# Four graph layers with layer norms: one over the standard deviation by a power on GpSimd, and another order of the first loads and projections

## The edit

- The logarithm and exponential on ScalarE, the Newton step on VectorE and VectorE's addition of epsilon go. GpSimd adds epsilon and raises the sum to the power -0.5, a tensor of exponents. GpSimd's program takes these at places between its other work.
- The adjacency matrix and the broadcast rows are issued once x has landed.
- In layer 0, half 1 of h is transposed ahead of the values of half 0, which are now projected ahead of the keys and queries of half 1; VectorE writes mask 0 between the two query halves.
- TensorE waits for the weights of layers 1 to 3 behind layer 0 and no longer ahead of it, and VectorE prepares them at chunk 3 and no longer at chunk 0 (`PREPARE_AT`).

```diff
-PREPARE_AT = 1
+PREPARE_AT = 3
...
                 sp.dma_start(xin[:, cs], a["x"][:, cs]).then_inc(S[f"x_in{i}"], 16)
+            sp.wait_ge(S["x_in1"], 16)
             for c in range(T):
                 sp.dma_start(edge[:, c, :].bitcast(I32), a["adjT"][c * P:(c + 1) * P, :]).then_inc(adjT_in[c], 16)
...
+            def inverse_deviation(i):
+
+                ts = slice(i * T // 2, (i + 1) * T // 2)
+                isds[0] += 1
+                pool.wait_ge(S["var_ready"], isds[0])
+                link(pool.tensor_scalar(rstd[:, ts], mv[:, ts, 1], LN_EPS, None, ALU.add))
+                pool.tensor_tensor(rstd[:, ts], rstd[:, ts], minus_half[:, ts],
+                                   ALU.pow).then_inc(S["isd_ready"], 1)
...
+            for i in range(2):
+                inverse_deviation(i)
 
             pool.wait_ge(S["hT_psum"], 2)
...
+                if m in (O0_AT // 2 - 1, CHUNKS0 - 2):
+                    inverse_deviation(0)
                 if m % T and m < CHUNKS0 - 1:
...
+            for i in range(2):
+                inverse_deviation(1)
             pool.wait_ge(S["s0_ready"], UNITS0)
+            pool.wait_ge(S["h_ready"], 4)
             for c in range(T):
                 if c == 1:
+                    for i in range(2):
+                        inverse_deviation(i)
                     pool.wait_ge(S["h_ready"], 6)
...
-            pool.wait_ge(S["h_ready"], 6)
             pool.tensor_tensor(blocks(xs[:]), blocks(xs[:]), repeat(rows[:, BO2, :], T),
                                ALU.add).then_inc(S["biased"], 1)
+            for i in range(2):
+                inverse_deviation(i)
...
+            def first_projections():
+
+                values = acc[:].rearrange("p i c -> p (i c)")
+                h_transposed(0, 0, slot[2])
+                pe.wait_ge(S["weights0_in"], 2 * 16)
                 for i in range(NH):
+                    project_T(0, slot[0], wT[:, WK, :], i).then_inc(S["k_psum"], 1)
+                    project_T(0, slot[1], wT[:, WQ, :], i).then_inc(S["q_psum"], 1)
+                    if i == 0:
+                        h_transposed(0, 1, slot[2])
+                    last = project_rows(values, hT, wT[:, WV, :], i)
+                last.then_inc(S["v_psum"], 1)
...
-            queries_keys(0)
+            first_projections()
+            layer0()
             pe.wait_ge(S["weights_in"], n_weights)
-            layer0()
             layer1()
...
-                act.wait_ge(S["var_ready"], isds[0])
-                link(go(lnv[:, ts], veps[:, ts], ACT.Ln))
-                go(isd[:, ts], lnv[:, ts], ACT.Exp, scale=-0.5).then_inc(S["isd_ready"], 1)
...
+            act.wait_ge(S["x_in1"], 16)
             act.dma_start(rows[:].rearrange("p r c -> p (r c)"),
                           a["rows"].broadcast_to((P, (A3_DST + 1) * P))).then_inc(S["rows_in"], 16)
...
                 v.wait_ge(S["isd_ready"], isds[0])
-                link(v.tensor_tensor(nwt[:, cs], isd[:, cs], isd[:, cs], ALU.mult))
-                link(v.scalar_tensor_tensor(out=nwt[:, cs], in0=nwt[:, cs], scalar=-0.5, in1=veps[:, cs],
-                                            op0=ALU.mult, op1=ALU.mult))
-                link(v.scalar_tensor_tensor(out=rstd[:, cs], in0=nwt[:, cs], scalar=1.5, in1=isd[:, cs],
-                                            op0=ALU.add, op1=ALU.mult))
...
+                    if n == PREPARE_AT:
                         prepare_weights()
                         softplus_start()
...
-            for i in range(NH):
-                queries0(i)
+            queries0(0)
             layer0_mask(0)
+            queries0(1)
             values(0)
             layer0()
```

More of the change, by code:

```diff
@@ L224, in build @@
         mv = sb("mv", [P, T, 2])
-        veps, lnv, isd, nwt, rstd = (sb(n, [P, T]) for n in ("veps", "lnv", "isd", "nwt", "rstd"))
+        rstd, minus_half = (sb(n, [P, T]) for n in ("rstd", "minus_half"))
         dmax1 = sb("dmax1", [P, 2])
@@ L330, in _ @@
         def _(pool):
[L331 to L334, removed]
+            link = Links(pool, S["pool_link"])
+            isds = [0]
+            def inverse_deviation(i):
[5 more added lines that the diff above has]
+                                   ALU.pow).then_inc(S["isd_ready"], 1)
+            link(pool.memset(ident[:], 0.0))
+            link(pool.affine_select(out=ident[:], in_=ident[:], compare_op=ALU.not_equal, fill=1.0, base=0,
+                                    pattern=[[-1, P]], channel_multiplier=1))
+            pool.memset(minus_half[:], -0.5)
             pool.memset(ones[:], 1.0)
@@ L337, in _ @@
             pool.memset(pick_k[:].bitcast(F32), 0.0)
-            pool.memset(pick_q[:].bitcast(F32), 0.0).then_inc(S["pool_link"], 1)
-            pool.wait_ge(S["pool_link"], 3)
+            link(pool.memset(pick_q[:].bitcast(F32), 0.0))
             pool.tensor_copy(identB[:], ident[:])
@@ L343, in _ @@
             last.then_inc(S["consts"], 1)
+            for i in range(2):
+                inverse_deviation(i)
             pool.wait_ge(S["hT_psum"], 2)
-            pool.tensor_scalar(hn[:], hn[:], 0.0, None, ALU.max).then_inc(S["pool_link"], 1)
-            pool.wait_ge(S["pool_link"], 4)
+            link(pool.tensor_scalar(hn[:], hn[:], 0.0, None, ALU.max))
             pool.wait_ge(S["rows_in"], 16)
@@ L462, in stack_heads, with queries_keys @@
                     mm(dst, flat[:, 0:P], parts[:, 1, cs], start=False, stop=True).then_inc(S["stack_psum"], 1)
-            def queries_keys(k):
+            def first_projections():
+                values = acc[:].rearrange("p i c -> p (i c)")
+                h_transposed(0, 0, slot[2])
+                pe.wait_ge(S["weights0_in"], 2 * 16)
                 for i in range(NH):
[L467 to L470, removed]
+                    project_T(0, slot[0], wT[:, WK, :], i).then_inc(S["k_psum"], 1)
[4 more added lines that the diff above has]
+                last.then_inc(S["v_psum"], 1)
+            def queries_keys():
+                for i in range(NH):
+                    h_transposed(2, i, slot[2])
+                    if i == 1:
                         stack_heads(0, range(EARLY_HEADS, H0))
-                    project_T(2 * k, slot[0], wT[:, 4 * k + WK, :], i).then_inc(S["k_psum"], 1)
-                    project_T(2 * k, slot[1], wT[:, 4 * k + WQ, :], i).then_inc(S["q_psum"], 1)
-                    if k == 1 and i == 0:
+                    project_T(2, slot[0], wT[:, 4 + WK, :], i).then_inc(S["k_psum"], 1)
+                    project_T(2, slot[1], wT[:, 4 + WQ, :], i).then_inc(S["q_psum"], 1)
+                    if i == 0:
                         keep_clock(slot[2][:, HALF:HALF + P], WARM)
                         stack_heads(0, range(EARLY_HEADS))
-                project_values(k)
-                if k == 1:
-                    stack_heads(1)
+                project_values(1)
+                stack_heads(1)
             def layer0():
@@ L748, in _ @@
             keep_clock(slot[0][:, 0:P], 8)
-            queries_keys(0)
+            first_projections()
+            layer0()
             pe.wait_ge(S["weights_in"], n_weights)
-            layer0()
             layer1()
-            queries_keys(1)
+            queries_keys()
             layer2()
@@ L844, in layer0 @@
                         softplus()
-                    if n == O0_AT // 2 + 2:
-                        inverse_deviation(0)
                     weights(2 * n + 1)
                 inverse_sums(CHUNKS0 - 2)
-                inverse_deviation(0)
                 inverse_sums(CHUNKS0 - 1)
@@ L882, in layer1 @@
                 upper_parts(0)
-                inverse_deviation(1)
                 stacked_keys(0, range(EARLY_HEADS))
@@ L913, in layer2 @@
                     go(tC[:, cs], slot[0][:, cs], ACT.Copy).then_inc(S["rzT2_ready"], 1)
-                for i in range(2):
-                    inverse_deviation(i)
                 act.wait_ge(S["nm2_ready"], UNITS2)
@@ L976, in _ @@
             for i in range(NH):
-                inverse_deviation(i)
-            act.wait_ge(S["weights0_in"], 2 * 16)
+                h_transposed(0, [i], at=2)
+                if i == 0:
+                    act.wait_ge(S["weights0_in"], 2 * 16)
             for i in range(NH):
-                h_transposed(0, [i], at=2)
                 keys0(i)
@@ L999, in _, with block_stats, norm_stats, half_stats @@
             link = Links(v, S["dve_link"])
-            isds = [0]
+            stats, isds = [0], [0]
             def half_blocks(i):
                 return range(T) if i is None else range(i * T // 2, (i + 1) * T // 2)
-            def norm_stats(i, src):
-                ts = half_blocks(i)
-                for t in ts:
+            def block_stats(i, src):
+                for t in half_blocks(i):
                     last = v.bn_stats(bnst[:, t, :], src[:, t * P:(t + 1) * P])
                 link(last)
-                for t in ts:
```

(28 more changed lines are left out.)

## The program it belongs to

```python
def _layernorm(x, axis=-1, eps=1e-05):
    m = jnp.mean(x, axis=axis, keepdims=True)
    v = jnp.var(x, axis=axis, keepdims=True)
    return (x - m) / jnp.sqrt(v + eps)

h = jnp.maximum(_layernorm(x), 0.0)
x = x + _L0_gnn_ref(h, adj, ...)   # attention in chunks of 128, 4 heads, clipped scores, layer norm at its end
h = jnp.maximum(_layernorm(x), 0.0)
x = x + _L1_gnn_ref(h, adj, ...)   # graph attention, one head, elu
h = jnp.maximum(_layernorm(x), 0.0)
x = x + _L2_gnn_ref(h, adj, ...)   # masked attention, 4 heads
h = jnp.maximum(_layernorm(x), 0.0)
x = x + _L3_gnn_ref(h, adj, adj[None], ...)   # graph attention with a prior, 8 heads
return x
```

## The kernel as it stood

| | us |
|---|---|
| median of 3 runs (318.77 to 321.77) | 320.77 |
| the profiled execution's own time | 319.17 |
| its span on the slowest core | 317.4 |
| TensorE matmul busy | 264.1 (83%) |
| VectorE busy | 248.3 (78%) |
| ScalarE busy | 208.1 (66%) |
| GpSimd busy | 143.2 (45%) |

### Profiler output for the unedited kernel

The page is one execution under the profiler, slowest core; times in us unless marked ns, Lnnn a source line. Parts: engine busy times, 40 slices in busy tenths (PEclk is TensorE's granted clock), DMA queues, the critical chain, the costliest instruction groups (busy, mean ns, idle before and its releaser), DMA issues.

```text
span 317.4 us, 5219 instructions; the slowest of 8 cores (313.6 to 317.4 us)
## 1 busy us (share of the span) xinstructions
PE 264.1 (83%) x2009; PEld 141.6 (45%) x2009; DVE 248.3 (78%) x471; ACT 208.1 (66%) x300; POOL 143.2 (45%) x75
## 2 busy tenths in 40 slices
PE   4465997999886675997979999999999849798885
PEld 4241221123112444994746777777766412122234
DVE  1556788777998748888489888888767799999963
ACT  1211787998863178914449888888723599978932
POOL 4081345693626100001999996000000069978960
PEclk9997999999999857899899999999999957867999
DMA  7994000000000100000342000000000000000001
GB/s 151 261 340 149 2 0 2 1 0 2 0 2 2 66 0 0 2 0 1 112 155 67 2 2 2 0 2 3 2 2 1 0 0 2 0 0 3 0 2 66
DMA packets 3913, 11.15 MB, mean 35 GB/s; under 512 B 688, under 2 KB 944, under 8 KB 3888
## 3 DMA queue, kind: packets, MB, share of 16 engines
q1 hardware_dynamic: 3456, 9.90, 9.8%
q10 hardware_dynamic: 432, 0.92, 1.5%
HBM read 10.29 MB, written 0.52 MB: 34 GB/s over the span
## 4 chain that ended last, share of the span: by engine, by line
PE 54%; DVE 24%; ACT 6%; issue 6%; DMA 5%; SPq 3%; DVEq 0%; ACTq 0%
PE psum L416 10%; PE acc L729 7%; PE psum L591 6%; PE acc L611 6%; DMA beta<-in_L_gnn_beta_tilde 5%; DVE ring L1362 3%; PE psum L579 3%; DVE ring L1123 3%; PE psum L432 3%; PE psum L495 3%; PE acc L519 3%; ACT ring L821 2%; PE acc L579 2%; PE acc L722 2%; DVE bnst L1011 2%
## 5 line engine op out<-in xcount | busy, mean ns | idle before, releaser
L402 POOL TENSOR_TENSOR tiles<-tiles,edge 128x1024 f32<-128x1024 f32 x20 | 46.9, 2379 | 64.2 <-ACT tiles L953 64.2
L383 POOL TENSOR_SCALAR maskB<-v 128x1024 bf16<-128x1024 int32 x8 | 28.8, 3630 | 44.8 <-DVE hn L1036 44.7
L821 ACT ACTIVATE ring<-psum 128x1024 f32<-128x1024 f32 x32 | 32.0, 1020 | 18.3 <-PE psum L503 18.3
L1260 DVE CUSTOM_DVE_ANT_0 ring<-psum,maskB 128x1024 f32<-128x1024 f32 x32 | 38.7, 1215 | 0.0
L893 ACT ACTIVATE ring<-ring,small 128x1024 f32<-128x1024 f32 x32 | 36.6, 1145 | 2.9 <-DVE small L1260 2.9
L375 POOL TENSOR_TENSOR xs<-xs,tC 128x512 f32<-128x512 f32 x13 | 20.4, 1571 | 32.9 <-DVE tC L1133 32.9
L729 PE MATMUL acc<-tiles,v 128*32 128x512 f32 x128 | 33.2, 664 | 1.3 <-POOL tiles L402 1.2
L416 PE MATMUL psum<-ident,ring 128*128 128x128 f32 x256 | 33.4, 273 | 0.0
L416 PEld LDWEIGHTS psum<-ident,ring 128*128 128x128 f32 x256 | 29.4, 141 | 5.6 <-issue 1.8
L1362 DVE SCALAR_TENSOR_TENSOR ring<-psum,vn,edge 128x1024 f32<-128x1024 f32 x24 | 29.1, 1275 | 0.7 <-PE acc L729 0.4
L1123 DVE TENSOR_SCALAR ring<-ring 128x1024 f32<-128x1024 f32 x26 | 21.8, 848 | 7.0 <-ACT ring L821 6.9
(11 more groups left out here) (245 smaller groups left out, 656.2 us busy)
## 6 DMA issues: line engine op xcount, KB each, us to landing
edge<-in_adjT SPq DMA_DIRECT2D x8, 512.0 KB, 15.2
v<-in_adj SPq DMA_DIRECT2D x8, 512.0 KB, 3.4
rows<-in_rows ACTq DMA_DIRECT2D x1, 640.0 KB, 11.3
xin<-in_x SPq DMA_DIRECT2D x2, 256.0 KB, 6.2
out<-xs SPq DMA_DIRECT2D x2, 256.0 KB, 2.0
wT<-in_matrices SPq DMA_DIRECT2D x1, 320.0 KB, 16.5
wT<-in_matrices ACTq DMA_DIRECT2D x1, 256.0 KB, 5.9
w<-in_L_gnn_W SPq DMA_DIRECT2D x2, 64.0 KB, 16.0
```

The source lines that it names most:

```text
L383: pool.tensor_scalar(maskB[:, c, :], adj_stage[:, c % 2, :].bitcast(I32), 0.0, -BIG, ALU.is_equal, ALU.mult).then_inc(S["maskN_ready"], 1)
L402: pool.tensor_tensor(tile, tile, edge[:, n % T, :], ALU.mult).then_inc(S["p3_pool"], 1)
L821: go(ring[:, u % RING, :], slot[slot0(u)], ACT.Exp, scale=SCALE).then_inc(S["e0_done"], 1)
L1260: v.tensor_tensor_reduce(out=ring[:, w % RING, :], in0=slot[1 - w % 2], in1=maskB[:, w // H0, :], scale=-SCALE, scalar=-FLOOR, op0=ALU.add ...
```

## A guess before measuring

The prediction took the first 30 us to be bound by a weight transfer that TensorE awaits; about 6 us from the start plus 3 us from five norms made 9 us, giving 312 us, range 306.5 to 317.5 us.

## Timing with the edit

The edit cost 0.8% of the run time.

The kernel became slower by 0.8%: a median of 322.31 us in 15 runs against 319.6 us in 15 runs before, a ratio of 1.008 with a 95% interval of 1.0061 to 1.0099. The prediction was 312 us. Two of the 15 runs after (329.48 and 328.30 us), in which one die showed a lower clock, are left out of the ratio.

The account below looks back on a forecast made before the run.

Parts of the forecast that it names:

- the sum: Whole kernel: about 6 us gained at the start plus 3 us at the norms, 9 us together.
- ScalarE's pair: In each norm: ScalarE's logarithm and exponential, 107.61 to 108.07 us; GpSimd's addition and power were counted as equal to it.
- the start: The kernel's first 30 us, bound by a transfer: a gain of about 6 us.
- the norms: Layer norms alone between stages: losing the Newton step (0.55 us) and an epsilon addition at five norms gains 3 us.
- TensorE's wait: Ahead of layer 0: with the wait for weights moved behind it, first scores follow the queries, gaining 6.3 us.
- an earlier x: At the start: loading x ahead of the rest starts the statistics some 1.5 us before 6.58 us, an estimate.
- the weight preparation and half of the values: Start and layer 0: preparation moved into chunk 3 and half the values ahead of the last queries cost 1.5 us.
- the sum of five norms: Norms on the path, two behind layer 0, one behind layer 1, two behind layer 2: 3 us gained.
- The strongest way to the other side: Six places on the path: power 2 us longer, costing 12 us, ending about 324 us; slower by over 1%: chance 0.05.

## Afterwards

### Why the prediction was wrong

**The main cause was not in the sum at all.** The sum counted GpSimd's addition and power as equal to ScalarE's pair, and put no price on what stands behind them in GpSimd's program. The change put GpSimd's part of the last norm ahead of its 8 products edge x mask in the program order of one engine. GpSimd waited 56.37 us for the variances behind layer 2, and the products, which had run unnoticed inside layer 2, ran for 16.69 us where VectorE stands alone on the path. There, four operations of the normalisation (`hn`, which is x less the mean, over the standard deviation) took 8.38 us instead of 1.12, and the stretch from the first residual sum behind layer 2 to the first tile of layer 3 took 25.78 us instead of 16.68. With the products alone put back ahead of the norm, the kernel took 312.42 us instead of 322.31; with the products alone made late in the kernel before, that kernel took 333.2 us instead of 319.35. The prediction asked what each operation costs and which engine gets it, and not what stands behind it in that engine's queue.

**"The sum is 9 us".** The sum had 6 us for the start and 3 us for the norms. Without the loss the change gains 319.35 - 312.42 = 6.9 us. That such a kernel would still meet the predicted 312 us is in part luck: the 9 us were taken from the 320.77 us of the first three runs, and the kernel before took 319.35 us over 19. Both terms were off in size, in opposite directions.

**The start: about 6 us forecast, 2.65 us measured with the new start alone** (its loads, projections and waits, with the norms left on ScalarE and VectorE). The forecast was 6.3 us for TensorE's wait, 1.5 us for an earlier x, and 1.5 us on the other side for the weight preparation and half of the values. The wait's part was right: TensorE's wait of 5.36 us for the weights went, and the first scores began 6.57 us earlier. They also ran faster, 1.14 us for the 8 products instead of 2.09: behind the idle time the granted clock was 0.61 of full speed from 27 to 31 us before, so partly at 1.2 GHz, and 1.00 (2.4 GHz) from 20.5 to 24.5 us after. What stood on the other side was larger. VectorE's masks 1 and 2, which the forecast had left out, took 4.26 us (2.30 before), as they now fell beside both of GpSimd's additions, to `hn` and to `xin`; the lead in the exponentials went from 7.95 us at chunk 1 (32.98 to 25.03 us) to 5.59 us at chunk 2. The weight preparation, before 2.5 us in idle time (27.07 to 29.58 us), now takes 3.6 us in the loop (35.02 to 38.64 us), and at chunk 5 the lead was 3.45 us (48.29 to 44.84 us). The timeline of the kernel after around it:

```profile
35.22 1.40 DVE L1100 TENSOR_TENSOR pair<-w,rows 128x128 f32<-128x128 f32 x1
...
41.27 1.06 PE L550 MATMUL acc<-ring,ones 128*32 128x512 f32 x8 [2.23 <-DVE ring L1132]
```

TensorE waits 2.23 us for a clip that stands behind the preparation. These two places together take 7.95 - 3.45 = 4.5 us of the lead, not 1.5. Nor did x come 1.5 us earlier: the statistics began at 6.32 us on the slowest core against 6.58, and on the 8 cores at 4.40 to 6.32 us against 4.19 to 8.10. No row had stood under that 1.5 us.

**The norms: 3 us forecast.** The kernel with the products put back takes 4.3 us less than the one with the new start alone (312.42 and 316.7 us), and differs from it in the norms and their places in the engines' programs. That the power equals ScalarE's pair was wrong: 0.23 and 1.04 us, with 0.08 us between them, stand against 0.46 us. That the Newton step is gone pays for it. From the aggregation to the application the norms behind layer 0 gained 0.18 and 0.28 us (1.88 to 1.70, and 1.75 to 1.47), and the last one behind layer 1 0.55 us (2.02 to 1.47). The norm ahead of layer 0, which the sum of five norms had left out, gained 0.89 us: its second application begins 4.10 us after the first statistics, 4.99 us before.

Behind layer 2 the power of the first half runs beside the statistics of the second, and the second application begins 5.37 us after the first residual sum, 6.44 us before. But only 0.18 of these 1.07 us reach layer 3: with the products put back, its first tile begins 16.50 us after that sum, 16.68 us before. The rows of that kernel, TensorE's and then VectorE's, show why:

```profile
232.69 2.50 PE L443 MATMUL acc<-ident 128*128 128x128 f32 x20
235.03 1.04 PE L437 MATMUL psum<-ident,hn 128*128 128x128 f32 x8
...
237.57 0.69 DVE L1318 TENSOR_REDUCE dmax<-psum 128x1 f32<-128x512 f32 x1 [2.67 <-PE psum L453]
```

TensorE has 20 products of its own (L443) ahead of the transposes of `hn`; they end 6.78 us after the residual sum in this kernel and in the one before. Before, the second application ended at 7.56 us, behind them; now it ends at 6.49 us, ahead of them, and VectorE's first reduction waits 2.67 us for TensorE instead of 1.61.

TensorE's clock differs between the cores, and that hides gains of this size. From the normalisation of the second half ahead of layer 2 to the first residual sum behind it, the slowest core took 86.83 us before and 85.35 us after. But this stretch took 85.3 to 85.4 us on five cores and 86.7 to 86.8 us on three before, and 85.2 to 85.4 us on five and 86.1 to 86.3 us on three after; the slowest core before was one of its three, and the slowest after one of its five. So these 1.48 us are not shown to come from the change. The view of stretches right behind that normalisation (its columns: the stretch and its length, busy time and count of PE, PEld, DVE, ACT and POOL, granted clock, DMA share, GB/s), of the slowest core before and after:

```profile
148.00:149.20 1.20, 0.37 (x2) 0.00 (x0) 1.16 (x6) 0.35 (x1) 0.00 (x0) 1.00 0.00 0
149.20:153.20 4.00, 3.94 (x13) 3.23 (x14) 1.29 (x3) 1.76 (x4) 3.92 (x2) 0.57 0.00 0
```

```profile
143.10:144.30 1.20, 0.64 (x3) 0.20 (x3) 1.17 (x5) 0.60 (x1) 0.00 (x0) 1.00 0.00 0
144.30:148.30 4.00, 4.00 (x18) 2.95 (x19) 2.30 (x4) 2.38 (x5) 3.97 (x2) 1.00 0.02 4
```

Before, TensorE was busy for 0.37 of 1.20 us while VectorE normalised, and then ran most of 4 us at 1.2 GHz (0.57 of full speed on the mean), with 13 products; after, it was busy for 0.64 of 1.20 us, stayed at 2.4 GHz and did 18. The longer gap does not decide it alone: on the five cores that took 85.3 to 85.4 us before, TensorE was busy for 0.33 or 0.34 us in the same 1.20 us, and it still kept 2.4 GHz and did 18 products in the next 4 us. Right behind this normalisation the clock fell on three cores before, on four with the new start alone, and on none after; but on three cores after it fell within the next 12 us (0.92 to 0.94 on the mean). No run varied the gap by itself, and what makes a core lose the clock stays open.

Of the 4.3 us, 0.89 + 0.18 + 0.28 + 0.55 + 0.18 = 2.08 us are thus placed; the other 2.2 us I have not placed.

**"The strongest way to the other side"** was a power 2 us longer than ScalarE's pair, which would have ended at about 324 us: the right engine and the wrong mechanism, and near the measured 322.31 us by luck. The addition and power are 0.9 us longer, and the kernel with all its powers and the products put back is faster than before by 2.1%.

### What to carry to other kernels

Where a small operation that waits for something late is put into an engine's program, look at what stands behind it there: everything behind it is delayed until that wait ends. Put long work whose inputs are ready ahead of the wait. And long GpSimd products of two tensors belong beside stages in which VectorE reads PSUM, not beside a short chain of VectorE operations on SBUF. Where they can't be moved, shorter instructions shorten each wait: with each late product cut in two halves of 512 columns the four operations took 4.51 us instead of 8.38, though the kernel, at 318.4 us instead of 322.31, got back only 3.9 of 9.9 us. A gain on one engine counts as far as the next engine's own work allows: of 1.07 us gained on VectorE behind layer 2, 0.18 were left at the first tile of layer 3, because TensorE's own products ended later.

### What the runs showed of the hardware

- Beside GpSimd's products of two 128x1024 or 128x512 tensors, VectorE's `TENSOR_SCALAR`, `TENSOR_TENSOR` and `SCALAR_TENSOR_TENSOR` with all tensors in SBUF wait until the product that runs has ended, one for one: 4 operations beside products of 2.09 us took 8.38 us, and beside instructions of 1.12 us 4.51 us. It hit operations with one tensor and scalars (`TENSOR_SCALAR`, 0.23 to 2.06 us on 8 columns) and with two tensors (`SCALAR_TENSOR_TENSOR`, 0.16 to 2.12 us on 4 columns). GpSimd's products lost nothing: 8 took 16.69 us here and 16.88 us inside layer 2. The Trainium skill says in "SBUF — State Buffer", section "Who interferes with whom", that where the two engines contend for the port pair that they share, the one that issues first holds it for a whole instruction, and the other blocks fully. The traces of the products agree.
- It does not hold for every pair of operations. In the kernel after, the four applications of the first half behind layer 2 took 1.08 us, although GpSimd's power ran in their midst (from 232.78 to 233.82 us). In layer 0 a clip, a `TENSOR_SCALAR` in SBUF, took 1.09 us from 79.26 us beside a GpSimd `TENSOR_SCALAR` that ran from 78.75 to 81.11 us, against 0.69 us with GpSimd idle; the four `BATCH_NORM_STATS2` behind it took 0.86 us, as elsewhere.
- Operations that read PSUM did not wait: the reductions L1318 kept 0.69 us beside the products, and layer 2's 32 maxima, of which some ran beside the products before and none after, took 1215 ns on the mean in both.
- GpSimd's power on 128x4 values took 1.04 us at all ten places of the kernel after; its addition of the same size took 0.23 us, at one place 0.39.
